# A state-space and expert layer on eight cores: the first tiles of dt and dtx spread from SBUF to SBUF

**Trace summary.** The page is one execution under the profiler, slowest core; times in us unless marked ns, Lnnn a source line. Parts: engine busy times, 40 slices in busy tenths (PEclk is TensorE's granted clock), DMA queues, the critical chain, the costliest instruction groups (busy, mean ns, idle before and its releaser), DMA issues.

```text
span 765.0 us, 6635 instructions; the slowest of 8 cores (758.2 to 765.0 us)
## 1 busy us (share of the span) xinstructions
PE 588.5 (77%) x1796; PEld 261.8 (34%) x1796; DVE 621.0 (81%) x891; ACT 479.8 (63%) x846; POOL 530.5 (69%) x242
## 2 busy tenths in 40 slices
PE   5897779888686568869878769868648596797994
PEld 2332234243232112224322224222114362464883
DVE  1286777666779899999799999799999987993546
ACT  2548656777766777586767676676764675540453
POOL 0008547665686998999889999899898799790000
PEclk9999789999888659979879989989859596597998
DMA  4166984833642062643242523151631230000000
GB/s 131 42 207 151 267 187 162 278 115 134 193 165 110 4 236 94 184 160 124 111 168 82 179 57 158 50 192 63 210 127 41 84 111 0 1 0 1 14 15 27
DMA packets 23131, 88.66 MB, mean 116 GB/s; under 512 B 3291, under 2 KB 4837, under 8 KB 15542
## 3 DMA queue, kind: packets, MB, share of 16 engines
q1 hardware_dynamic: 23094, 88.24, 35.1%
HBM read 74.20 MB, written 14.03 MB: 115 GB/s over the span
## 4 chain that ended last, share of the span: by engine, by line
PE 36%; DVE 21%; issue 14%; POOL 12%; ACT 10%; DMA 5%; DVEq 0%; SPq 0%; ACTq 0%; POOLq 0%
DVE h L1292 10%; PE mb L1399 8%; POOL u L926 6%; POOL p L939 6%; DVE u L1266 4%; PE fb L1441 3%; PE fb L1430 3%; DMA dtx_s<-dtx_d 3%; PE y L1574 3%; PE mb L1430 3%; ACT da L844 2%; PE mb L1467 2%; PE fb L1418 2%; DMA dtx_d<-dt_and_rows 2%; PE fb L1514 1%
## 5 line engine op out<-in xcount | busy, mean ns | idle before, releaser
L1292 DVE TENSOR_TENSOR_SCAN h<-da,state,u 128x512 f32<-128x512 f32 x256 | 311.8, 1263 | 18.0 <-ACT da L844 14.2
L939 POOL TENSOR_TENSOR p<-h,c_rows 128x2048 f32<-128x2048 f32 x63 | 286.1, 4542 | 47.0 <-DVE h L1292 39.9
L844 ACT ACTIVATE da<-dt_s,a_neg 128x512 f32<-128x512 f32 x384 | 256.8, 686 | 94.5 <-DVE h L1292 72.6
L926 POOL TENSOR_TENSOR u<-dtx_s,b_rows 128x1024 f32<-128x1024 f32 (+1 forms) x96 | 234.5, 2446 | 60.1 <-DVE h L1280 48.9
L1266 DVE TENSOR_TENSOR u<-b_ps,dtx_s 128x1024 f32<-128x1024 f32 (+1 forms) x80 | 100.4, 1256 | 8.4 <-DMA dtx_s<-dtx_d 4.8
L1574 PE MATMUL y<-p,fold 128*32 128x512 f32 x504 | 76.1, 681 | 30.6 <-POOL p L939 30.4
L1280 DVE SCALAR_TENSOR_TENSOR h<-da,u 128x512 f32<-128x512 f32 x128 | 82.8, 683 | 19.7 <-ACT da L844 15.4
L1441 PE MATMUL fb<-x_t,fw 128*128 128x512 f32 x128 | 68.0, 658 | 19.9 <-DMA fw<-in_fw 11.1
L1430 PE MATMUL mb<-xi,fw 128*128 128x512 f32 x112 | 54.1, 628 | 4.3 <-ACT xc L730 4.3
L1399 PE MATMUL mb<-zs,ident 128*128 128x512 f32 x48 | 31.5, 744 | 21.5 <-DVE zs L1057 12.0
L1441 PEld LDWEIGHTS fb<-x_t,fw 128*128 128x128 f32 x128 | 24.9, 204 | 57.4 <-issue 43.0
(11 more groups left out here) (291 smaller groups left out, 848.3 us busy)
## 6 DMA issues: line engine op xcount, KB each, us to landing
dtx_s<-dtx_d SPq DMA_DIRECT2D x24, 1024.0 KB, 8.8
dt_s<-dt_d SPq DMA_DIRECT2D x16, 1024.0 KB, 5.5
dt_s<-to_end_d SPq DMA_DIRECT2D x8, 1026.0 KB, 8.9
b_rows<-bc SPq DMA_DIRECT2D x6, 1024.0 KB, 6.2
dtx_d<-dt_and_rows SPq DMA_DIRECT2D x24, 256.0 KB, 4.9
dt_d<-dt_and_rows SPq DMA_DIRECT2D x16, 256.0 KB, 2.5
c_rows<-bc SPq DMA_DIRECT2D x16, 256.0 KB, 5.0
x_t<-in_x_t SPq DMA_DIRECT2D x6, 512.0 KB, 4.5
```

Source lines behind the costliest of these rows:

```text
L844: nc.scalar.activation(da[s % DA][:, :], src, ACT.Exp, scale=a_neg[:, w.dir, s:s + 1]).then_inc(s_exp, 1)
L926: nc.gpsimd.tensor_tensor(u[:, at + own:at + 4, :], dtx_s[:, i % 2, own:4, :], b_rows[:, w.buf, q:q + 1, :].broadcast_to([P, 4 - own, T]), ...
L939: nc.gpsimd.tensor_tensor(p[:, to:to + 4, :], h[:, at:at + 4, :], c_rows[:, q:q + 1, :].broadcast_to([P, 4, T]), ALU.mult).then_inc(s_mul, 1)
L1292: nc.vector.tensor_tensor_scan(h[:, s % RING, :], da_s, u_s, state[:, w.dir, s:s + 1], ALU.mult, ALU.add).then_inc(s_scan, 1)
```

**Timings so far.**

- median of 3 runs: 766.32 us
- profiled execution: 766.95 us
- its span (slowest core, core 2): 765.0 us
- TensorE busy: 588.5 us (77%)
- VectorE busy: 621.0 us (81%)
- ScalarE busy: 479.8 us (63%)
- GpSimd busy: 530.5 us (69%)
- granted TensorE clock, 8 cores: 0.852 to 0.860

**Computes.**

```python
xi, z = jnp.split(x @ in_W.T, 2, axis=-1)
xc = silu(depthwise_conv(xi, conv_w) + conv_b)          # 512 channels
x_dbl = xc @ xproj_W.T                                  # 16 + 16 + 16 rows
dt = softplus(x_dbl[..., :16] @ dt_W.T + dt_b)
Bm, Cm = x_dbl[..., 16:32], x_dbl[..., 32:]
A = -exp(A_log)
# for each time: h = exp(dt*A)*h + (dt*x)*B ;  y = sum_n h*C
y = (y + xc * D) * silu(z)
```

**Modification.** In window 0 alone, tiles 0 and 1 of `to_end` and dtx are no longer written to DRAM. Four transfers for `to_end` and four for dtx per tile copy every fourth channel's row straight from SBUF to the four partitions that want it. The four B rows of window 0 are loaded by four transfers with a semaphore each, the first ahead of tile 0's spread and the other three behind it. x_proj of window 0 writes PSUM bank `da[2]` and not `fb`. ScalarE's exponential of A_log comes behind the copy of x_proj (XP) and not ahead of window 1's first copy.

```diff
+        s_first_b = [sem(f"s_first_b{q}") for q in range(4)]
...
-            if w.at == 0 and kind in "xcd" and name != "xp":
+            if w.at == 0 and name == "xp":
+                return da[2]
+            if w.at == 0 and kind in "xcd":
...
         def spread_loads(w, i):
-            return 16 * (2 * w.at + i // 2 + 1)
+            return 16 * (2 * w.at + i // 2 + 4)
+
+        def dt_kept(w, i):
+            return (s_dt_s[i], 64) if w.at == 0 and i < 2 else (s_kept_dt[i], 16 * (w.at + (0 if i < 2 else 1)))
+
+        def dtx_kept(w, i):
+            return (s_dtx_s[i], 64) if w.at == 0 and i < 2 else (s_kept[i], 16 * (w.at + (0 if i < 2 else 1)))
...
+            def load_first_b(q):
+
+                sp.wait_ge(s_crow, 16)
+                src = a["bc"][0, q:NST:4, :]
+                sp.dma_start(b_rows[:, 0, q, :], src.unsqueeze(0).broadcast_to([SUB, 4, T])).then_inc(s_first_b[q], 16)
+
+            def spread_at_once(i):
+
+
+                def spread_dt(c):
+                    sp.dma_start(dt_flat[:, i, c * (T + 1):(c + 1) * (T + 1)],
+                                 to_end[c::4, i, :].unsqueeze(1).broadcast_to([SUB, 4, T + 1])).then_inc(s_dt_s[i], 16)
+
+                sp.wait_ge(s_dve, FRONT.dve_at(WINDOWS[0], f"ss{i}"))
+                spread_dt(0)
+                sp.wait_ge(s_dve, FRONT.dve_at(WINDOWS[0], f"dx{i}"))
+                for c in range(4):
+                    sp.dma_start(dtx_s[:, i, c, :], dt[c::4, i, :].unsqueeze(1).broadcast_to([SUB, 4, T])
+                                 ).then_inc(s_dtx_s[i], 16)
+                for c in range(1, 4):
+                    spread_dt(c)
+
             first = WINDOWS[0]
             load_front(first)
             put_rows(first)
-            load_b(first)
-            for i in range(2):
-                keep_both(first, i)
-                load_spread(first, i)
+            load_first_b(0)
+            spread_at_once(0)
+            for q in range(1, 4):
+                load_first_b(q)
+            spread_at_once(1)
             for i in range(2, NT):
                 keep_both(first, i)
             load_front(WINDOWS[1])
...
             for f, name in FRONT.act.at_first():
                 front(f, name)
-                if name == f"S{NT - 1}":
+                if name == "XP":
                     act.wait_ge(s_ident, 32)
                     av = a_neg[:, :, :].rearrange("p d s -> p (d s)")
                     nc.scalar.activation(av, av, ACT.Exp).then_inc(s_set_act, 1)
...
-                if g == 0:
-                    pool.wait_ge(s_b, 16 * (w.at + 1))
+                if w.at == 0 and i == 0:
+                    pool.wait_ge(s_first_b[q], 16)
+                elif g == 0:
+                    pool.wait_ge(s_b, 16 * w.at)
...
             def b_to_psum(w, g):
 
-                if g == 0:
-                    pe.wait_ge(s_b, 16 * (w.at + 1))
+                if w.at == 0 and g < 4:
+                    pe.wait_ge(s_first_b[g], 16)
+                elif g == 0:
+                    pe.wait_ge(s_b, 16 * w.at)
```

More of the change, by code:

```diff
@@ L532, in load_spread @@
             def load_spread(f, i):
-                sp.wait_ge(s_kept_dt[i], 16 * (f.at + 1))
-                sp.wait_ge(s_kept[i], 16 * (f.at + 1))
+                sp.wait_ge(*dt_kept(f, i))
+                sp.wait_ge(*dtx_kept(f, i))
                 user, tile = (f, i - 2) if i >= 2 else (following(f, -1), i + 2)
@@ L708, in front @@
                         if f.at == 1:
-                            act.wait_ge(s_kept[i], 16)
+                            act.wait_ge(*dtx_kept(WINDOWS[0], i))
                         elif f.at == WARM:
-                            act.wait_ge(s_kept[i % 2], 16 * WARM)
+                            act.wait_ge(*dtx_kept(WINDOWS[WARM - 1], i % 2))
                         elif i < 2:
-                            act.wait_ge(s_kept_dt[i + 2], 16 * f.at)
+                            act.wait_ge(*dt_kept(following(f, -1), i + 2))
                         if f.at >= WARM and i >= 2:
-                            act.wait_ge(s_kept_dt[i - 2], 16 * (f.at + 1))
+                            act.wait_ge(*dt_kept(f, i - 2))
                         op = nc.scalar.activation(dt_slot(f, i), ps, ACT.Relu)
@@ L754, in b_to_psum @@
                 if g == 0:
-                    act.wait_ge(s_b, 16 * (w.at + 1))
+                    act.wait_ge(s_b, 16 * w.at)
                 act.wait_ge(s_u_vec, GROUPS * w.at + g)
@@ L811, in expert @@
                         for i in range(NT):
-                            act.wait_ge(s_kept_dt[i], 16 * len(WINDOWS))
-                            act.wait_ge(s_kept[i], 16 * len(WINDOWS))
+                            act.wait_ge(*dt_kept(LAST, i))
+                            act.wait_ge(*dtx_kept(LAST, i))
                     ps = x.up[e // 2 % len(x.up)]
@@ L1079, in front @@
                         dve.wait_ge(s_pe, FRONT.pe_at(f, f"sm{i}"))
-                        dve.wait_ge(s_kept_dt[i], 16 * f.at)
+                        dve.wait_ge(*dt_kept(following(f, -1), i))
                         each, more = front_bank(f, f"sm{i}")[:, ::-1], no_log
@@ L1095, in front @@
                     if f.at == WARM and i < 2:
-                        dve.wait_ge(s_kept[i + 2], 16 * WARM)
+                        dve.wait_ge(*dtx_kept(WINDOWS[WARM - 1], i + 2))
                     elif f.at > WARM and i < 2:
-                        dve.wait_ge(s_kept[i + 2], 16 * f.at)
+                        dve.wait_ge(*dtx_kept(following(f, -1), i + 2))
                     elif f.at >= WARM:
-                        dve.wait_ge(s_kept[i - 2], 16 * (f.at + 1))
+                        dve.wait_ge(*dtx_kept(f, i - 2))
                     op = nc.vector.scalar_tensor_tensor(dtx_slot(f, i), front_bank(f, f"sm{i}")[:, :], no_log[:, 0:1],
```

**Outcome.** The edit hardly moved the run time (-0.28%).

The changed kernel is faster by 0.28%: the ratio to the kernel before is 0.9972, 95% interval 0.9961 to 0.9982. That is 2.15 us, where 3.5 us had been forecast. The medians of all 20 runs of each, taken side by side, are 765.99 us and 767.91 us; the ratio is of the fast runs alone, without those in which some cores ran at a lower granted clock and the time was longer by some per cent. The slowest core of the profiled execution, core 4, spans 762.5 us.

A forecast was written before the change was run, and what follows sets the result against it. No engine was taken as full; a chain of waits through dtx's DRAM write and read back set the start of the steps. 766.3 - 3.7, with a little lost again, gave 762.8 us; range 758.5 to 766.3 us.

The forecast's parts named there:

- the first steps wait for the two passes through DRAM: Start of the steps: dtx of tile 0 written (5.08 us), read back (10.76 us); removing both gains only 2.7 us.
- x_proj in its own bank brings 1.5 us: Window 0's front: x_proj skips waiting for ScalarE's copy of fb; its copy moves from 32.64 to about 31.1 us.
- GpSimd's u "ready before": Second step: its 2.02 us wait for GpSimd goes, since GpSimd's u can be ready before; that extra is not kept.
- the front ending 1.5 us earlier: VectorE's front, a chain behind the copy of x_proj, ends at 52.9 us, 1.5 us earlier.
- not 4.2 us: First step: gains 2.7 us from the DRAM passes plus 1.5 us from the front, 4.2 us.
- not over 6 us: Second step: gains over 6 us, as it no longer waits 2.02 us for GpSimd.
- the shift of 3.7 us: Window 1's convolution, behind the front's last dt on TensorE: ScalarE copy moves from 59.25 to about 55.6 us.
- the shift is handed on to the end: All later steps: the 3.7 us reaches the end, less some for sixteen spread transfers that SyncE issues one by one.
- slow small transfers: Strongest way to the other side: B row 1 or tile 0 lands some 6 us behind the front; 768.5 us or so.

**Why the prediction was right in its direction and too large.**

The main cause of the measured outcome: the kernel got faster because x_proj no longer waits for another bank user, and not because of the spread. With the own bank alone (and the exponential of A_log moved behind the copy of x_proj) the ratio was 0.9957, 3.3 us faster; with the spread alone it was 1.0021, 1.6 us slower. The early landing that the spread buys lets GpSimd start its first u inside VectorE's front, and the two engines then hold each other up. With one wait that keeps GpSimd out until the front is done, the same change measured 0.9931 in place of 0.9972.

The times below are means of the 8 cores, unless a core is named, and moments are counted from the start of window 1's first matmuls.

- The prediction had the first steps wait for the two passes through DRAM and not for VectorE's front, by 2.7 us. That was right for core 2, the one it was read from: there the front ended at 54.4 us and the first u began at 57.1 us. In the mean the gap was 1.4 us, and on two of the eight cores the first u of GpSimd began before the front had ended. With the passes gone, tile 0 lies in SBUF at about 44 us on core 4.
- That x_proj in its own bank brings 1.5 us was right as a mechanism and too small in size. On the six cores where x_proj ran at the full clock it brought 1.8 us (1.65 us against core 2), and in the mean the first dtx came 2.3 us earlier. On 2 of 8 cores of the kernel before, x_proj ran 5.33 us in place of 3.63 us behind TensorE's idle time.
- The step that failed is the one that had GpSimd's u "ready before" and the front ending 1.5 us earlier at the same time. Each is true only without the other. GpSimd's first u came 5.3 us earlier, and the front ended 0.7 us later than before, with a running sum of 3.86 us (1.23 us free) and a dtx of 3.72 us (0.69 us free) on core 0, and a dtx of 3.96 us on five others. The first h gained 1.2 us and not 4.2 us, the second 2.8 us and not over 6 us.
- So the shift of 3.7 us that was forecast for window 1's convolution was 1.1 us at the copy that the forecast named (at 59.25 us on core 2) and 1.4 us at the last one. With GpSimd held back it was 3.6 us and 4.0 us, and the time fell by 0.69%, or 5.3 us.
- That the direction came out right is owed to the bank. Of the 3.7 us, 1.5 us were for the bank and the other 2.2 us for the spread, which by itself cost 1.6 us; the bank by itself brought 3.3 us, about twice its share.
- That the shift is handed on to the end was right in its sign: in all seven kernels, which have one part or one wait more or less, an earlier last conv copy went with a lower time, but for one pair that the intervals do not part. The sizes match only roughly (1.4 us at the copy and 2.15 us at the end; 4.0 us and 5.3 us with GpSimd held back; 3.7 us later and 1.6 us slower with the spread alone). Why they differ stays open.
- The way in which the time was to end on the other side, slow small transfers, did not come about: tile 0's landed 2.5 us after issue, and with the spread alone and GpSimd held back the kernel was still faster than before (0.9982). The real way was the clash, and it was in the profile of before. Timeline of the kernel before, core 4, from the view of 48 to 60 us, where tile 0 landed early, at about 53.1 us:

```profile
53.16 7.28 POOL L926 TENSOR_TENSOR u<-dtx_s,b_rows 128x1536 f32<-128x1536 f32 x2 [1.77 <-DMA dtx_s<-dtx_d]
53.28 3.86 DVE L1088 TENSOR_TENSOR dt_and_rows<-xc,dt_and_rows 128x512 f32<-128x512 f32 x1
```

The same operation took 0.69 us on core 2. The rows of core 4 show the price of what the change was going to make common; those of core 2 do not.

The Trainium skill, page "SBUF — State Buffer", section "SBUF: two separate sides", on the port pair that VectorE and GpSimd share, says that it is "an exclusive lock, not a bandwidth split", held for the whole instruction, and that VectorE takes part in it in a 2-port mode, or with two SBUF inputs against a GpSimd operation that reads SBUF. The trace agrees: GpSimd's u reads SBUF, what was held beside it (3.61 to 3.97 us) reads two operands from SBUF, and what reads one from PSUM ran beside GpSimd at 0.68 and 0.69 us.

**What to carry to other kernels.**

Before an input is brought in earlier, ask which engine it sets free and what that engine will run beside; between VectorE and GpSimd each such meeting added 2.4 to 3.3 us to VectorE's operation here. A wait that keeps the engine off the critical path back can be worth more than the early data. And an idle stretch of TensorE ahead of a chain can cost twice: here 2 us of waiting and, on some cores of the same kernel, 1.7 us more at a lower granted clock behind it. So the same stretch has to be read on all cores and not only on the slowest.

**What the runs showed of the hardware that was not expected.**

- An operation of VectorE on two SBUF operands that meets a u of GpSimd (about 3.4 us) is lengthened to 3.61 to 3.97 us, whether it needs 0.69, 0.75 or 1.23 us free. Two such u took 7.72 us beside the front on core 0 of the changed kernel, where three took 10.23 us, 3.41 us each, beside operations with a PSUM operand.
- Copies from SBUF to SBUF in rows of 2 KB, spread to four partitions each, landed 2.5 us after issue with nothing but their like under way (tile 0, core 4; 345 to 390 GB/s moved on that core meanwhile), and some 5.8 us after issue behind the B rows (tile 1). For tile 0's dtx, four of 256 KB stand for a write and a read back that took 5.08 + 10.76 = 15.8 us.
- x_proj ran 5.33 us in place of 3.63 us on 5 of 24 cores of the kernels with x_proj in bank fb (behind 1.97 to 2.28 us of idle TensorE), and on none of 32 where the idle time was gone. Cores that kept the full clock had been idle for up to 2.24 us, so the idle time's length does not decide it.
